# Message stages of a three-layer graph network: a stage of its own, or the tail of the gather before it

**Profiler page.** The page is one execution under the profiler, slowest core; times in us unless marked ns, Lnnn a source line. Parts: engine busy times, 40 slices in busy tenths (PEclk is TensorE's granted clock), DMA queues, the critical chain, the costliest instruction groups (busy, mean ns, idle before and its releaser), DMA issues. The chain is left out here.

```text
span 2733.8 us, 32702 instructions
## 1 busy us (share of the span) xinstructions
PE 1831.8 (67%) x7228; PEld 1279.8 (47%) x7228; DVE 1146.5 (42%) x2434; ACT 639.7 (23%) x1508; POOL 1529.2 (56%) x1555
## 2 busy tenths in 40 slices
PE   4766666666766565656766656653978996359992
PEld 2444444455344444443444444442547664346671
DVE  8676766643611111114311111127934447742223
ACT  2211111111411111112311111113422443414440
POOL 0387877776167777773477777771522353204441
PEclk9999898999989999898898898886969998559996
DMA  4323233333233333332433333330000151202125
GB/s 114 94 87 95 83 93 89 91 95 92 85 111 104 106 104 103 105 104 85 121 105 103 106 105 105 102 93 24 0 16 0 33 161 30 93 10 64 64 64 156
DMA packets 112712, 232.20 MB, mean 85 GB/s; under 512 B 32683, under 2 KB 64245, under 8 KB 112331
## 3 DMA queue, kind: packets, MB, share of 16 engines
q0 software_dynamic: 64544, 175.49, 22.2%
q1 hardware_dynamic: 47273, 51.94, 6.4%
q10 hardware_dynamic: 770, 3.20, 0.3%
HBM read 194.29 MB, written 36.24 MB: 84 GB/s over the span
## 5 line engine op out<-in xcount | busy, mean ns | idle before, releaser
L804 POOL DMA_INDIRECT ga_got<-table_y,slot_row x1176 | 1200.3, 1021 | 466.0 <-issue 242.9
L829 PE MATMUL bank<-ga_got,ga_hot 128*125 x2928 | 843.9, 439 | 569.9 <-SPq L794 539.4
L829 PEld LDWEIGHTS bank<-ga_got,ga_hot 128*125 128x125 f32 x2928 | 594.5, 213 | 804.1 <-issue 712.7
L902 DVE TENSOR_TENSOR ga_hot<-consts,slot_dst 128x500 f32<-128x500 f32 (+1 forms) x372 | 249.1, 672 | 1006.4 <-PE bank L829 974.0
L883 ACT ACTIVATE aggr<-bank 125x256 f32<-125x256 f32 x300 | 115.2, 384 | 1318.1 <-PE bank L829 1318.1
L2013 POOL DMA_INDIRECT table_ys<-ex_y,ex_dest x56 | 55.4, 990 | 117.7 <-DVE ex_y L2093 117.7
L2008 POOL DMA_INDIRECT ex_xs<-table_h,ex_token x56 | 54.4, 972 | 98.3 <-SPq L2002 81.6
L2035 PE MATMUL bank<-ex_w,ex_xT 128*128 x224 | 107.1, 601 | 3.2 <-ACT ex_xT L2065 3.2
L2052 PE MATMUL bank<-ex_w,ex_hT 128*128 x448 | 106.6, 381 | 1.7 <-ACT ex_hT L2075 1.0
L738 PE MATMUL bank<-me_w_rel,me_hT 128*125 128x512 f32 x200 | 96.1, 605 | 0.0
L643 POOL COPY HT<-me_hT 128x250 f32 (+1 forms) x50 | 24.2, 483 | 125.1 <-ACT me_hT L712 125.1
(11 more groups left out here) (366 smaller groups left out, 2697.4 us busy)
## 6 DMA issues: line engine op xcount, KB each, us to landing
ga_got<-table_y,slot_row POOLq DMA_INDIRECT x1176, 2.8
table_y<-me_y SPq DMA_DIRECT2D x50, 224.0 KB
ex_w<-in_L_ffn_W SPq DMA_DIRECT2D x16, 512.0 KB
table_y<-fr_y SPq DMA_DIRECT2D x25, 224.0 KB
ex_got<-table_ys SPq DMA_DIRECT2D x10, 560.0 KB
X<-in_x POOLq DMA_DIRECT2D x5, 625.0 KB, 9.0
table_x<-ata_xt SPq DMA_DIRECT2D x25, 113.8 KB
table_h<-ro_HN SPq DMA_DIRECT2D x5, 560.0 KB
```

The lines of the kernel that those rows point to most:

```text
L804: nc.gpsimd.indirect_dma_start(got[:, t % RING, :], None, table_y, bass.IndirectOffsetOnAxis(ap=slots.row[:, t:t + 1], axis=0)).then_inc(g ...
L829: nc.tensor.matmul(sum_banks[:, bass.ds(bank, 1), :].rearrange("p o d -> p (o d)"), hot[:, QUAD * (step % HOTS) + i, :], got[:, bass.ds(sl ...
L902: v.tensor_tensor(hot[:, s:s + n, :], c.iota_f[:, 0:P].unsqueeze(1).to_broadcast(wide), slots.dst[:, pairs[0]:pairs[0] + n].unsqueeze(2).t ...
```

**Starting point.**

| | before |
|---|---|
| median of 3 runs | 2727.68 us (2725.48 to 2728.95) |
| the profiled execution: time, span | 2735.84 us, 2733.8 us |
| mean granted TensorE clock | 0.874 |
| busy share of the span: PE, VectorE, ScalarE, GpSimd | 67%, 42%, 23%, 56% |
| indirect fetches of the gathers, GpSimd (L804) | 1176, 1200.3 us busy |
| products of the message stages, TensorE (L738) | 200 instructions, 96.1 us busy |

**Computes.**

```python
def _L0_gnn_ref(x, W, bias, loop_w, ln_gamma, ln_beta, src, dst, etype):
    is_r0 = (etype == 0)[:, None]
    h = x
    for l in range(N_LAYERS):
        xs = h[src]
        m = jnp.where(is_r0, xs @ W[l, 0], xs @ W[l, 1])
        agg = jax.ops.segment_sum(m, dst, num_segments=n)
        hn = _layer_norm(agg, ln_gamma[l], ln_beta[l])
        hn = hn + bias[l]
        hn = hn + h @ loop_w[l]
        if l < N_LAYERS - 1:
            hn = jax.nn.relu(hn)
        h = hn
    return h
...
```

**Change tried.** The message stage of layers 1 and 2 is no longer a block of its own; a class `Messages` adds its work to the engines' programs of the gather before it. In the last steps of the gather's last group VectorE takes the statistics of blocks whose sums are complete, four blocks a step, and works out the variances in two parts (blocks 0 to 17 and 18 to 24). The message weights are loaded at the start of the last group, in layer 0 into memory of the sort. After the last step VectorE normalises, scales and adds as before, with loops written out; the rectifying pass of its own goes, and the copy that takes a transposed block out of PSUM rectifies instead and writes straight to `HT`, from which the products then read, so `hT` and GpSimd's copies go.

```diff
@@ -177,6 +177,18 @@
         order.then(v.reciprocal(self.rstd[:, :], self.rstd[:, :]))
         order.engine.wait_ge(var_ready, 1)
         order.then(v.tensor_tensor(self.nmr[:, :], mean2, self.rstd[:, :], ALU.mult))
+
+    def variance(self, order, part):
+
+        v, fin = self.nc.vector, self.fin
+        m0, s0, m1, s1 = (self.stats[:, part, i] for i in (1, 2, 4, 5))
+        mean2, d, s, var = (fin[:, i, part] for i in range(4))
+        order.then(v.tensor_tensor(d, m0, m1, ALU.subtract))
+        order.then(v.tensor_tensor(s, s0, s1, ALU.add))
+        order.then(v.scalar_tensor_tensor(out=d, in0=d, scalar=0.25, in1=d, op0=ALU.mult, op1=ALU.mult))
+        order.then(v.tensor_scalar(d, d, LN_EPS, None, ALU.add))
+        order.then(v.scalar_tensor_tensor(out=var, in0=s, scalar=1.0 / D, in1=d, op0=ALU.mult, op1=ALU.add))
+        order.then(v.tensor_tensor(mean2, m0, m1, ALU.add))
     def root(self, act, var_ready, std_ready):
         act.wait_ge(var_ready, 1)
@@ -636,109 +648,128 @@
         yield
-def keep_turned(c, pool, HT, hT, t_ready, kept):
...
-def message_stage(c, layer, aggr, selfp, HT, table_y):
...
+class Messages:
+    FIRST = 18
+    def __init__(self, c, scope, layer, area, sums, HT, table_y):
+        self.c, self.layer, self.aggr, self.selfp, self.HT = c, layer, sums.aggr, sums.selfp, HT
+        n_ = lambda name: f"me{layer}_{name}"
+        if area is None:
+            area = c.sb(scope, n_("area"), [128, 4 * D + RELS * D * 2 + 2 * RELS * D + D])
+        else:
+            area = area[:, :].bitcast(F32)
+        sizes = [2 * D, 2 * D, 2 * RELS * D, D, 2 * RELS * D]
+        at = [0, *itertools.accumulate(sizes)]
+        at = [i + area.shape[1] - at[-1] for i in at]
+        h, normed, y, gamma, w_rel = (area[:, at[i]:at[i + 1]] for i in range(5))
+        self.h, self.normed = (b[0:P, :].rearrange("p (b d) -> p b d", b=2) for b in (h, normed))
+        self.y, self.gamma, self.w_rel = y[0:P, :].rearrange("p (b d) -> p b d", b=2), gamma[0:P, :], w_rel.rearrange("p (k d) -> p k d", k=2)
+        self.ty = table_y.rearrange("(r p t) d -> p r t d", r=RELS, t=WIN)
+        self.landed, self.order_s, self.var_ready, self.std_ready, self.normed_s, self.scaled_s, self.h_ready, self.turned, self.t_ready, self.products, self.y_ready = c.sem(
+            *(n_(n) for n in ("landed", "order", "var", "std", "normed", "scaled", "h_ready", "turned", "t_ready", "products", "y_ready")))
+        self.y_stored = [c.sem(n_(f"y_stored{i}")) for i in range(2)]
+        self.k = 0
+    def load(self, sp):
+        A, layer = self.c.A, self.layer
+        for r in range(RELS):
+            sp.dma_start(self.w_rel[:, :, r * D:(r + 1) * D], A["L0_gnn_W"][layer, r].rearrange("(k p) n -> p k n", k=2)).then_inc(self.landed, 16)
+        sp.dma_start(self.gamma, row_bcast(A["L0_gnn_ln_gamma"][layer - 1], P)).then_inc(self.landed, 16)
+    def sync(self, sp):
+        for t in range(WIN):
+            sp.wait_ge(self.y_ready, t + 1)
+            by_sixteen(sp, self.ty[:, :, t, :], self.y[:, t % 2, :].rearrange("p (r d) -> p r d", r=RELS), self.y_stored[t % 2])
+        sp.wait_ge(self.y_stored[0], 32 * (WIN // 2 + 1))
+        sp.wait_ge(self.y_stored[1], 32 * (WIN // 2))
+    def statistics(self, dve, evacuated, windows):
+        c, v, order = self.c, self.c.nc.vector, Order(dve, self.order_s)
+        order.k = self.k
+        for t in windows:
+            dve.wait_ge(evacuated, (GROUPS - 1) * WIN + t + 1)
+            v.bn_stats(c.stats[:, t, :], self.aggr[:, t, :]).then_inc(self.order_s, 1)
+            order.k += 1
+        if self.FIRST - 1 in windows or WIN - 1 in windows:
+            dve.wait_ge(self.order_s, order.k)
+            c.variance(order, slice(0, self.FIRST) if self.FIRST - 1 in windows else slice(self.FIRST, WIN))
+        if WIN - 1 in windows:
+            dve.sem_inc(self.var_ready, 1)
+            dve.wait_ge(self.std_ready, 1)
+            order.then(v.reciprocal(c.rstd[:, :], c.rstd[:, :]))
+            order.then(v.scalar_tensor_tensor(out=c.nmr[:, :], in0=c.fin[:, 0, :], scalar=-0.5, in1=c.rstd[:, :], op0=ALU.mult, op1=ALU.mult))
+        self.k = order.k
+    def vector(self, dve):
+        c, v = self.c, self.c.nc.vector
+        def norm(t):
+            wait_from(dve, self.h_ready, t - 1)
+            v.tensor_scalar(self.normed[:, t % 2, :], self.aggr[:, t, :], c.rstd[:, t:t + 1], c.nmr[:, t:t + 1], ALU.mult, ALU.add).then_inc(self.normed_s, 1)
+        def scale(t):
+            dve.wait_ge(self.normed_s, t + 1)
+            v.tensor_tensor(self.normed[:, t % 2, :], self.normed[:, t % 2, :], self.gamma, ALU.mult).then_inc(self.scaled_s, 1)
+        def add_self(t):
+            dve.wait_ge(self.scaled_s, t + 1)
+            wait_from(dve, self.turned, t - 1)
+            v.tensor_tensor(self.h[:, t % 2, :], self.normed[:, t % 2, :], self.selfp[:, t, :], ALU.add).then_inc(self.h_ready, 1)
+        dve.wait_ge(self.landed, 16 * (RELS + 1))
+        for t in range(-2, WIN):
+            for step, lead in ((add_self, 0), (scale, 1), (norm, 2)):
+                if 0 <= t + lead < WIN:
+                    step(t + lead)
+    def scalar(self, act):
+        nc, c = self.c.nc, self.c
+        def copy_t(t):
+            act.wait_ge(self.turned, t + 1)
+            nc.scalar.activation(self.HT[:, :, t * SLOT:t * SLOT + P], c.banks[SUMS + 1 + t % 2][:, 0:256].rearrange("p (k n) -> p k n", k=2)[:, :, 0:P],
+                                 ACT.Relu).then_inc(self.t_ready, 1)
+        def copy_y(t):
+            act.wait_ge(self.products, t + 1)
+            if t >= 2:
+                act.wait_ge(self.y_stored[t % 2], 32 * (t // 2))
+            nc.scalar.activation(self.y[:, t % 2, :], c.banks[t % 2][0:P, :], ACT.Copy).then_inc(self.y_ready, 1)
+        c.root(act, self.var_ready, self.std_ready)
+        for t in range(-1, WIN):
+            if t + 1 < WIN:
+                copy_t(t + 1)
+            if t >= 0:
+                copy_y(t)
+    def tensor(self, pe, evacuated):
+        nc, c = self.c.nc, self.c
+        def turn(t):
+            pe.wait_ge(self.h_ready, t + 1)
+            wait_from(pe, self.t_ready, t - 1)
+            for k in range(2):
+                last = nc.tensor.transpose(c.banks[SUMS + 1 + t % 2][:, k * 128:k * 128 + P], self.h[:, t % 2, k * 128:(k + 1) * 128], c.ident[0:P, 0:P])
+            last.then_inc(self.turned, 1)
+        def multiply(t):
+            pe.wait_ge(self.t_ready, t + 1)
+            wait_from(pe, self.y_ready, t - 1)
+            for k in range(2):
+                last = nc.tensor.matmul(c.banks[t % 2][0:P, :], self.HT[:, k, t * SLOT:t * SLOT + P], self.w_rel[:, k, :], start=(k == 0), stop=(k == 1))
+            last.then_inc(self.products, 1)
+        pe.wait_ge(self.landed, 16 * (RELS + 1))
+        turn(0)
+        pe.wait_ge(evacuated, GROUPS * WIN)
+        for t in range(WIN):
+            if t + 1 < WIN:
+                turn(t + 1)
+            multiply(t)
 class GraphSums:
@@ -751,7 +782,7 @@
         self.landed = [c.sem(f"ga_gathered{i}") for i in range(RING)]
-def gather_stage(c, layer, sums, HT, mix, table_y, slots, sort):
+def gather_stage(c, layer, sums, HT, mix, table_y, slots, sort, messages):
@@ -790,8 +821,14 @@
                 for i, n in enumerate(("L0_gnn_bias", "L0_gnn_ln_beta")):
                     sp.dma_start(bias[:, i, :], row_bcast(A[n][layer], P)).then_inc(landed, 16)
                 for t in range(GROUPS * TILES):
+                    if messages and t == (GROUPS - 1) * TILES:
+                        if first:
+                            sp.wait_ge(sort.placed, GROUPS - 1)
+                        messages.load(sp)
                     sp.wait_ge(gathered[t % RING], 16 * (layer * ROUNDS + t // RING + 1))
                     sp.sem_inc(arrived, 1)
+                if messages:
+                    messages.sync(sp)
             @block.gpsimd
             def _(pool):
@@ -865,6 +902,8 @@
                             next(steps)
                         for t in blends_at(step):
                             blend(t)
+                if messages:
+                    messages.tensor(pe, evacuated)
             @block.scalar
             def _(act):
@@ -888,6 +927,8 @@
                     evacuate(v)
                     if v + SUMS < GROUPS * WIN:
                         preload(v + SUMS)
+                if messages:
+                    messages.scalar(act)
             @block.vector
             def _(dve):
@@ -940,6 +981,11 @@
                             next(mixing, None)
                     for t in blends_at(step - 2):
                         keep_blend(t)
+                    if messages and step >= STEPS - 5:
+                        begun = QUAD * (step - 2 - (GROUPS - 1) * QUADS) - TILES
+                        messages.statistics(dve, evacuated, range(max(begun, 0), min(begun + QUAD, WIN)))
+                if messages:
+                    messages.vector(dve)
```

(7 more changed lines are left out.)

**Predicted.** Between gathers, last eviction, VectorE's chain and then TensorE's tile pace were taken to bound the kernel. Savings of 8.1 and 10.6 us gave 2709.0 us; with 0 to 2 us a layer possible, the forecast was 2708.5 us, between 2702 and 2714.

**Outcome.** New time over old: 0.9956, so close to no change.

The changed kernel took 2715.28 us (median of five executions, 2713.34 to 2718.83) where the kernel before took 2728.22 us beside it (2725.48 to 2731.03): a ratio of 0.9956 with an interval of 0.9945 to 0.9967, 12.9 us less. The forecast was 2708.5 us, 19.2 us less than the 2727.68 us that it started from, and its range ended at 2714: faster, as forecast, but outside the range.

What follows compares the result with a forecast made beforehand.

Steps and rivals of the forecast that it cites:

- the direction: Whole kernel: faster by over 0.2% at chance 0.92, within 0.2% at 0.05, slower at 0.03.
- the sum: Message stages between gathers: 8.1 us saved in layer 0 plus 10.6 us in layer 1, 18.7 us together, giving 2709.0 us.
- Which statistics stay on the path: VectorE at the gather's end: three of 25 statistics stay behind layer 0's final blend, one behind layer 1's last eviction; 0.33 us each.
- The rectifying pass goes from the path: Ahead of layer 0's first transposes: the separate rectifying copy, 0.56 us, no longer delays them.
- the pace per tile stays: Message tiles after the first: TensorE still sets 1.94 us a tile, 1.88 us of it the product.
- A shorter idle of TensorE: Start of the message tiles: less idling may spare part of TensorE's slow first tile, 0 to 2 us a layer.
- The strongest way to the other side: Each gather's last group: weight loads ahead of arrivals and statistics between blends delay its end over 9 us; about 2732 us.

**Why the direction and the sum were right and the range was wrong.**

**The main cause of the measured outcome** is the stretch between a gather's last sum (the end of its last eviction) and the next gather's first fetch. It took 70.3 and 70.2 us in an ordinary execution of the kernel before (a second trace, 2724.8 us long), and 60.6 and 60.7 us in the changed one: 19.2 us less. Most of it is the statistics that now run under the gather's last sums: with these alone put back behind the last step, the first transposes, with which TensorE's part of the messages begins, came 12.6 and 11.3 us after the last eviction in place of 5.7 and 4.3, the stretches took 67.6 and 65.9 us, which gives back 12.2 of the 19.2, and the kernel took 2722.6 us. The other 7.0 us go with the rest of the change, the barrier and the rectifying pass among it, and were not measured apart. With the same new message code in a block of its own the kernel took 2730.8 us beside 2727.8 for the kernel before, so it is the join that pays, not the code.

**Which statistics stay on the path: right.** The prediction read the order of VectorE's loop: in layer 0 the last three blocks' statistics stand behind the final blend, in layer 1 only the last block's is left. By its working the first transposes come 5.5 and 4.3 us after the last eviction; they came at 5.7 and 4.3, and at 5.3 and 4.3 in a second trace.

**The rectifying pass goes from the path, the pace per tile stays: right.** The pass took 0.56 us ahead of the first transposes; the copy out of PSUM now rectifies in 0.38 us, as long as the plain copy did. A tile still takes 1.93 us, nearly all of it TensorE's products.

**A shorter idle of TensorE would spare up to 2 us a layer of the slow first tile: it spared nothing that shows.** The idle fell from 13.6 and 15.3 us to 5.3 and 4.7 us, but that is no less slow a start. In layer 1 to 2 the first four products of the changed kernel took 3.62 us, where four take 1.88 once the pace has settled:

```profile
1254.78 3.62 PE L764 MATMUL bank<-me_area,HT 128*125 128x512 f32 x4
```

The reason is TensorE's granted clock, which the prediction did not look at. In the changed kernel's windows view (stretch: its length, then busy times, and behind them the granted clock, a share of 2.4 GHz, with the DMA's share and rate last) it is 0.50 over these products and 1.00 over later ones:

```profile
1254.80:1258.40 3.60, 3.60 (x6) 1.41 (x6) 2.04 (x7) 0.38 (x1) 0.00 (x0) 0.50 0.00 0
1270.90:1274.70 3.80, 3.80 (x14) 1.77 (x13) 2.17 (x6) 1.73 (x4) 0.00 (x0) 1.00 0.48 133
```

A product takes 1.06 us at the lower level (1.2 GHz) and 0.59 at the upper. The first three to six of the 100 products were slow (over 0.7 us) in each message stretch of both kernels, four stretches of either: after idles of 13.6 to 15.3 us before, of 4.7 to 5.3 us after the change. From the first transposes to the last copy of a product it is 51.5 and 53.0 us in the changed kernel, 53.2 and 51.8 in an ordinary execution of the old.

**The strongest way to the other side, a gather slowed by more than 9 us by the weight loads and the statistics put into it: not there.** Layer 0's last sum comes at 690.5 and 693.3 us in two executions of the changed kernel, against 692.8 and 688.7 before; from the first fetch to the last sum of layer 1's gather it is 497.9 and 497.0 us, against 500.0 and 497.8.

**The step that failed: from the sum of the stretches to the time, and to a range of 6 us on either side.** The prediction took its 18.7 us off the median of before as if all else lasted the same; it put any change of the rest at nothing and gave no reason. The sum itself was right for the two stretches: they gained 19.2 us, or 17.8 to 20.6 by which two traces are compared, so that the close agreement is in part luck. The kernel before was no moving mark either, with medians of 2727.7 to 2728.2 us in five sets of executions. But the changed kernel took 2715.3 us at the median of five executions and 2710.6 us at that of another six, 12.9 and 17.3 us less than the kernel before beside it. The three executions that the prediction had lay within 3.5 us of each other; later ones of the same kernel run from 2721.3 to 2735.5 us.

In the first trace of the changed kernel the rest is 7.8 us longer than in an ordinary execution of before (19.2 us gained in the stretches, 11.4 in the span): 2.8 us in layer 2's gather and 3.1 us behind it, both code that the change leaves as it is, 1.8 us up to layer 0's last sum, and 0.1 us in layer 1's gather. In its second trace the first two are gone (-0.2 and 0.4 us), while layer 0's last sum comes 4.6 us later than in that execution of before; in the first trace of before it came 4.1 us later too.

The longer gather is the time that GpSimd spends on its fetches. The windows view over layer 2's fetches, of the instructions on the fetched tiles alone (stretch: its length, busy times of TensorE, weight loads and GpSimd, then clock and DMA), of the ordinary execution of before:

```profile
1326.90:1819.80 492.90, 277.01 (x966) 194.90 (x967) 373.74 (x392) 0.89 0.37 106
```

of the changed kernel's first trace:

```profile
1309.70:1805.20 495.50, 280.24 (x966) 196.71 (x967) 376.32 (x392) 0.88 0.37 105
```

of its second:

```profile
1310.10:1802.80 492.70, 270.50 (x966) 191.07 (x967) 373.57 (x392) 0.91 0.37 106
```

and of the kernel before cut off behind the third gather:

```profile
1329.80:1827.50 497.70, 281.77 (x966) 199.09 (x967) 378.58 (x392) 0.88 0.37 105
```

Each has 392 fetches and 119.1 us between them; only the time that GpSimd spends on them differs, by up to 5 us, and the longest is in code of the kernel before. Half of the fetches take 0.946 us or less in these four traces; what differs is how many take over 1.1 us: 8, 15, 8 and 22. What makes a fetch long is not shown. Behind the gathers, the first trace of the changed kernel has one wait of 2.81 us for the landing of a scatter in the expert stage:

```profile
2662.19 0.42 DVE L2139 TENSOR_TENSOR ex_y<-ex_b,bank 128x256 f32<-128x256 f32 x1 [2.81 <-DMA table_ys<-ex_y,ex_dest]
```

In the ordinary execution of before the same instruction waits 1.30 us, for TensorE, so this is 1.5 us of the 3.1; the rest of them adds up from small differences either way.

**What stays open** is why the whole changed kernel mostly gains less than its stretches. With all that follows the third gather left out, the two kernels differ by 20.0 us, as the stretches do (1848.1 and 1828.1 us); the whole kernels by 14.5 us when the eleven executions of the changed one are taken together (median 2713.3 us against 2727.8). That puts the missing part behind the graph layers, if it is more than chance, but the traces don't bear it out: that part took 901.3 and 901.6 us before and 904.4 and 901.7 us after, 903.5 us with the new message code in a block of its own and 899.5 us in the joined kernel with late statistics. All of them run the same code there.

**What to carry to other kernels.**

When a serial chain stands between two stages, read from the engines' own order which of its pieces can run under the last work of the stage before, and sum only what is left behind the last input; here that placed the first transposes within 0.3 us in either layer, and gave 18.7 us for two stretches that gained 19.2. A stage's gain is known better than the kernel's time: the message stretches differ by at most 1.3 us between two executions of one kernel, the whole kernel's time by up to 14 and 16 us. So compare the same stretch in two traces of either kernel, and take the range of the time from the spread of all that the change doesn't touch, which three executions don't show. Where a joined stage is split into parts to run early (here the variance), the parts cost more than the whole (1.3 us) if they do end up on the path.

**What the runs showed of the hardware.**

392 indirect fetches in a row, issued by GpSimd without a wait, took from 492.3 to 497.7 us in eight traces of the same piece of code; the time between two of them was always 0.30 to 0.32 us, and a few long fetches made the difference: 7 of over 1.1 us in the shortest, 22 in the longest, beside a median of 0.95 us. Sixteen statistics in a row on VectorE did not lengthen the fetches beside them (0.94 to 0.95 us each). TensorE's first products behind an idle of 4.7 us ran at a granted clock of 0.50, as those behind 15.3 us did: 1.06 us a product, where it takes 0.59 us at 1.00.
